# Cross-attention and a transformer block on eight cores: context keys, value tails and biases at other places in TensorE's queue, one softmax group subtracted ahead

## Chip, cores and metric

One Trainium2 chip, all 8 cores, each with one batch element of 128 tokens; the cores exchange nothing. The metric is the device time in microseconds of the slowest core.

## What is computed

`x` is 128 tokens of 160 per core, `ctx` 77 rows of 256. All in float32.

```python
# layer 0: 20 heads of 8
q, k, v = heads(x @ to_q_w), heads(ctx @ to_k_w), heads(ctx @ to_v_w)
x = merge(softmax(q @ k.T / sqrt(8)) @ v) @ to_out_w + to_out_b + x
# layer 1: 20 heads of 64, inner width 1280
n = layer_norm(x, g1, b1); x = x + attention(n, n,   wq1, wk1, wv1, wo1) + bo1
n = layer_norm(x, g2, b2); x = x + attention(n, ctx, wq2, wk2, wv2, wo2) + bo2
h = layer_norm(x, g3, b3) @ w1 + c1; a, gate = split(h)
x = (a * gelu(gate)) @ w2 + c2 + x
```

## The kernel before, in words

Everything is one tile of 128 tokens, and the program is straight-line code: for each engine a queue written out by hand (`_(pe)`, `_(act)`, `_(dve)`, `_(pool)`, and `_(sp)` for the loads), with semaphores between them. An instruction that waits holds up all behind it in its queue. The 8 PSUM banks are given out by `psum_places` (line 79): each bank has a list of named uses, `fills`/`is_filled` and `drains`/`is_drained` count them, and `free` lets PE wait until the use before was read out. 20 heads make 5 groups of 4 (`GROUPS`) for the softmax and 3 pairs of banks (`PAIRS`) for scores and outputs.

Layer 0 (PE lines 457 to 486): `scores0` of a group; on VectorE `maximum`, for groups in `SUBTRACTED` (1 and 3) also `subtract_maximum`, after which ScalarE's `exps` needs one exponential over 308 elements where other groups need four with a readout each, and VectorE a `sums`; `turn` transposes a group on PE, `turned` copies it out (groups 0, 2, 3 on VectorE, 1 and 4 on ScalarE). `heads0` multiplies with the values, `spread_reciprocals` and `turn_reciprocals` lay out the divisors, `divide_heads0` divides, and the output product (lines 484 and 486) adds to a bank that `residual` began with tokens and bias. The ten blocks of the context keys for the last attention (`context_keys`, banks `K2`) stand between these: blocks 0, 1 and 2 between the turns, 3 and 4 ahead of the output product, 5 to 8 behind it, 9 behind `turn_normalised(0)`.

`normalise` (VectorE, with one power on GpSimd) gives `z` and a scaled identity; `turn_normalised` multiplies them into 128 rows (`LT`) and the 32 remaining rows four times over (`LTT`), so that products with 160 rows are one of 128 rows (main) and one of 32 (tail), and four tails can use the array's four row groups side by side. `qk_tails` (line 392) does the tails of 20 blocks of queries and keys, six banks `P`; `qk_mains` the mains; `scores(1, pair)` the scores between them; `self_values` (line 434) tails and mains of the values in four parts of 320 columns, behind the scores. Then `turn(1, g)` each waits for GpSimd's `divide` (line 854), which waits for VectorE's `reciprocals`, which wait for ScalarE's exponentials. Behind `heads` and `output` the values of the context (`context_values`, banks `V2`, of 512, 512 and 256 columns, two chunks each) stand in the second normalisation (part 0, half of part 2) and between the turns of the last attention (part 1, the rest). After the last attention come `WARM_AFTER_A2` = 8 dummy products while VectorE normalises, then the feed-forward part, whose output bank is begun by a bias product between the mains and the last ten products (lines 546 to 550).

SP issues the loads in the order of lines 210 to 247; `second` (384 KB: value and output weights of layer 0 and the identity) is one load on one semaphore.

## Time and profile before

| | us |
|---|---|
| median of the 2 runs | 76.49 (75.95 and 77.03) |
| profiled execution, its own time | 75.91 |
| span of its slowest core, first to last instruction | 74.1 |
| spans of the eight cores | 73.0 to 74.1 |
| granted clock of TensorE, as a share of full, over the cores | 0.998 to 1.000 |

The rows below are of core 0, the slowest; times are us from the start of its span. The 1.8 us between the span and the execution's own time lie around the program. In a timeline row the first number is the start, the second the time to the end of the last of the merged instructions, `xN` how many there are, and a bracket tells for how long the engine was idle before and what released it. A float32 product is two PE instructions, a transpose one. Ends of matmuls are modelled; starts are better evidence.

### The profile page before, as it was taken

What the parts mean: (1) busy time and instruction counts of PE and PEld (TensorE: products, weight loads), DVE (VectorE), ACT (ScalarE), POOL (GpSimd) and SP (SyncE); (2) the same over time, 40 slices, a digit from 0 to 9 for tenths busy, and PEclk for the clock granted to TensorE, in tenths of its full rate; (3) what the DMA queues carried; (4) which work ended last, traced back from release to release, by engine and by line L of the source; (5) the groups of instructions that cost most, each with busy time, mean ns of one, the idle gap of its engine ahead of it and who ended that gap; (6) DMA issues with size and microseconds to landing.
All of it is one profiled execution on the core that took longest, in us unless ns stands there. A gap on an engine that the chain in (4) does not pass through costs nothing.

```text
span 74.1 us, 1691 instructions; the slowest of 8 cores (73.0 to 74.1 us)
## 1 busy us (share of the span) xinstructions
PE 67.2 (91%) x624; PEld 56.4 (76%) x624; DVE 32.5 (44%) x89; ACT 34.4 (46%) x141; POOL 16.6 (22%) x29
## 2 busy tenths in 40 slices
PE   4999789999999999999699999999598998989970
PEld 4996559969999998667399936998155897979950
DVE  2020896902830339689700074248478000370530
ACT  0602599521040339899437004016998638411800
POOL 7991000000202000558800022000464300020000
PEclk9999999999999999999999999999999999999999
DMA  0888999999999898997885000000000000000001
GB/s 8 251 149 238 273 333 285 301 280 311 253 181 271 262 272 251 339 303 157 200 280 165 0 0 0 0 0 0 0 0 9 0 0 0 9 0 0 0 0 44
DMA packets 6857, 10.06 MB, mean 136 GB/s; under 512 B 737, under 2 KB 5185, under 8 KB 6850
## 3 DMA queue, kind: packets, MB, share of 16 engines
q1 hardware_dynamic: 6656, 9.76, 48.3%
q10 hardware_dynamic: 194, 0.20, 0.8%
q8 instruction: 5, 0.08, 0.5%
q14 instruction: 2, 0.02, 0.1%
HBM read 9.87 MB, written 0.08 MB: 134 GB/s over the span
## 4 chain that ended last, share of the span: by engine, by line
PE 77%; ACT 8%; DVE 6%; POOL 4%; issue 2%
PE bank L256 26%; PE bank L390 13%; ACT probs L570 7%; PE bank L266 6%; PE bank L335 6%; PE bank L303 5%; PE bank L291 5%; POOL probs L858 4%; PE bank L314 3%; PE bank L273 2%; PE bank L422 2%; PE bank L402 2%; PE bank L549 2%; DVE nmax L677 2%; PE bank L443 2%
## 5 line engine op out<-in xcount | busy, mean ns | idle before, releaser
L570 ACT ACTIVATE probs<-bank,nmax 128x77 f32<-128x77 f32 (+1 forms) x52 | 16.9, 368 | 5.2 <-DVE nmax L677 5.1
L858 POOL TENSOR_TENSOR probs<-probs,recip 128x512 f32<-128x512 f32 (+1 forms) x10 | 8.6, 869 | 16.6 <-DVE recip L696 16.6
L570 ACT ACTIVATION_READ_ACCUMULATOR probs<-bank,nmax 128x1 f32 x52 | 12.1, 234 | 0.0
L303 PEld LDWEIGHTS bank<-second,probs 128*77 128x77 f32 (+1 forms) x60 | 6.7, 145 | 4.8 <-issue 4.5
L303 PE MATMUL bank<-second,probs 128*77 128x128 f32 (+1 forms) x60 | 8.7, 277 | 1.6 <-POOL probs L858 1.6
L390 PE MATMUL bank<-nT,w 128*128 128x128 f32 x80 | 10.0, 280 | 0.0
L677 DVE TENSOR_REDUCE nmax<-bank 128x4 f32<-128x308 f32 (+3 forms) x17 | 7.7, 496 | 4.5 <-PE bank L291 2.5
L390 PEld LDWEIGHTS bank<-nT,w 128*128 128x128 f32 x80 | 9.2, 192 | 0.5
L862 POOL TENSOR_TENSOR rstd<-mv,half 128x1 f32<-128x1 f32 x3 | 1.7, 551 | 27.3 <-DVE mv L749 27.3
L746 DVE BATCH_NORM_STATS2 stats<-bank 128x6 f32<-128x160 f32 x3 | 1.0, 332 | 14.3 <-PE bank L256 14.3
L256 PE MATMUL bank<-wo,oT 128*128 128x160 f32 x40 | 6.2, 306 | 0.3 <-ACT oT L601 0.3
L256 PEld LDWEIGHTS bank<-wo,oT 128*128 128x128 f32 x40 | 5.5, 190 | 0.8 <-ACT oT L601 0.5
L607 ACT ACTIVATE nT<-bank,vectors 128x128 f32<-128x128 f32 x3 | 1.4, 457 | 9.9 <-PE bank L256 9.9
L266 PE MATMUL bank<-zeros 128*128 128x128 f32 x28 | 4.9, 343 | 1.1 <-DVE zeros L663 1.1
L266 PEld LDWEIGHTS bank<-zeros 128*128 128x128 f32 x28 | 4.5, 251 | 1.1 <-DVE zeros L663 1.1
L291 PE MATMUL bank<-k,qT 64*128 64x128 f32 (+1 forms) x80 | 5.2, 278 | 0.1
L256 PE MATMUL bank<-wv,first_k 128*77 128x512 f32 (+1 forms) x12 | 5.2, 526 | 0.0
L256 PE MATMUL bank<-first_k,wk 128*128 128x96 f32 x40 | 5.1, 272 | 0.0
L291 PEld LDWEIGHTS bank<-k,qT 64*128 64x128 f32 x80 | 4.8, 187 | 0.5 <-issue 0.2
L256 PEld LDWEIGHTS bank<-first_k,wk 128*128 128x128 f32 x40 | 4.9, 192 | 0.0
L722 DVE COPY probs_t_ctx<-bank 77x512 f32<-77x512 f32 x6 | 4.0, 679 | 1.2 <-PE bank L303 1.2
L601 ACT ACTIVATE oT<-bank 128x512 f32<-128x512 f32 (+1 forms) x6 | 2.9, 524 | 2.2 <-PE bank L335 2.2
(103 smaller groups left out, 94.1 us busy)
## 6 DMA issues: line engine op xcount, KB each, us to landing
w<-in_w SPq DMA_DIRECT2D x5, 640.0 KB, 9.3
wo<-in_wo SPq DMA_DIRECT2D x2, 800.0 KB, 13.3
wk<-in_wk SPq DMA_DIRECT2D x2, 640.0 KB, 8.9
wv<-in_wv SPq DMA_DIRECT2D x1, 1280.0 KB, 19.0
w<-in_w SPq DMA_DIRECT2D x1, 400.0 KB, 7.0
second<-in_second SPq DMA_DIRECT2D x1, 384.0 KB, 6.9
first_k<-in_first_k SPq DMA_DIRECT2D x2, 128.0 KB, 2.9
tails_qk<-in_tails SPq DMA_DIRECT2D x4, 64.0 KB, 7.1
```

What stands on the lines that cost most here:

```text
L256: done = nc.tensor.matmul(dst, lhsT, rhs, start=first and k == 0, stop=last and k == len(terms) - 1)
L266: nc.tensor.matmul(banks[at][:, 0:TOK], zeros[:, :], zeros[:, :], start=True, stop=True)
L291: done = nc.tensor.matmul(bank("S", a, 2 * pair + odd)[:, n * keys:n * keys + keys], qT[rows, m, :], k[rows, m, :], start=True, stop=True)
L303: done = nc.tensor.transpose(dst[0:keys, j * TOK:j * TOK + TOK], probs[:, g, j * keys:j * keys + keys], ident)
L314: done = nc.tensor.matmul(dst[r:r + 32, c:c + TOK], v0[:, 20 * HD0 * g + 4 * HD0 * j:20 * HD0 * g + 4 * HD0 * (j + 1)], probs_t[0][:, g, j ...
L335: done = nc.tensor.matmul(dst[r:r + 64, n * TOK:n * TOK + TOK], v[:, h * HD1:h * HD1 + HD1], probs_t[a][:, g, j * TOK:j * TOK + TOK], star ...
L390: return nc.tensor.matmul(dst[:, n * TOK:n * TOK + TOK], w1[:, w, col:col + 128], nT[:, :], start=False, stop=last)
L570: done = nc.scalar.activation(probs[:, g, c], bank("S", a, tile)[:, j * keys:j * keys + keys], ACT.Exp, bias=nmax[:, a, g, first + j:first ...
L601: nc.scalar.activation(oT[:, blocks[0]:blocks[-1] + 1, :], bank("AV", a, pair)[:, 0:len(blocks) * TOK].rearrange("p (m t) -> p m t", t=TOK ...
L677: done = nc.vector.tensor_reduce(nmax[:, a, g, first:first + n], bank("S", a, tile)[:, 0:n * keys].rearrange("p (j n) -> p j n", n=keys), ...
L722: nc.vector.tensor_copy(probs_t[a][0:keys, g, :], bank("T", a, g)[0:keys, :]).then_inc(*drains("T", a, g))
L858: nc.gpsimd.tensor_tensor(p, p, recip[:, a, g, :].unsqueeze(2).broadcast_to([128, 4, keys]), ALU.mult).then_inc(norm_done, 1)
```

## The change

- Layer 0: group 4 is subtracted ahead too. ScalarE copies turned groups 0, 1, 3 and 4, VectorE group 2. No context keys before the output product; the bias product stands behind the last turn. `turn(0, 0)` stands ahead of the scores of group 4.
- The visit: `qkv_tails` does the value tails (512, 512 and 256 columns, row groups 1 to 3) between four blocks of queries and keys in row group 0, and the last two tiles of queries and keys share one bank, so `P` has five banks and VectorE reads the last one in two instructions with one release. `self_values` has only mains, in three parts.
- Group 4 of the self-attention is divided on VectorE (`norm_done_dve`); turned group 3 is copied on ScalarE.
- Context keys: blocks 0 to 4 in the first normalisation, 5 to 9 in the second (line 45 is as before). Context values: all behind the scores of the last attention. `turn(2, 4)` ahead of `output(2, 0)`.
- The bias of the last bank stands behind 7 dummy products instead of ahead of the last ten products.
- Loads: `second` in three parts, identity first, with `x` ahead of the output weights of layer 0; the two halves of the keys' weights, the values' tails and the output weights of the self-attention change places. Banks are given out anew in `psum_places`.

```diff
-V1N = INNER // 4
+V1N = VN
...
-WARM_UP, WARM_AFTER_A2 = 6, 8
-
-
-SUBTRACTED = ((0, 1), (0, 3))
+WARM_UP, WARM_AFTER_A2 = 6, 7
+
+
+SUBTRACTED = ((0, 1), (0, 3), (0, 4))
...
-QK_TILES = (("Q", 0, 4, 0, 0), ("K", 0, 4, 1, 0), ("Q", 4, 4, 2, 0), ("K", 4, 4, 3, 0), ("Q", 8, 2, 0, 512), ("K", 8, 2, 1, 512))
+QK_TILES = ((0, 0, "Q", 0, 4, 0, 0), (1, 0, "K", 0, 4, 1, 0), (2, 0, "Q", 4, 4, 2, 0), (3, 0, "K", 4, 4, 3, 0), (4, 0, "Q", 8, 2, 0, 512), (4, 2, "K", 8, 2, 0, 768))
...
+        def normalised_group(a, g):
+
+            return (norm_done_dve, 1) if (a, g) == (1, GROUPS - 1) else (norm_done, nth(a - 1, g) - (a == 2))
...
+            width = sum(SECOND.values())
+            for n, (a, b) in enumerate(((width - SECOND["ident"], width), (0, SECOND["wv0"]), (SECOND["wv0"], width - SECOND["ident"]))):
+                if n == 2:
+                    sp.dma_start(x_in[:, :], d["x"]).then_inc(ld_x, 16)
+                sp.dma_start(second[:, a:b], d["second"][:, a:b]).then_inc(ld_second[n], 16)
...
-            load_keys(0)
-            load_keys(1)
-            sp.dma_start(x_in[:, :], d["x"]).then_inc(ld_x, 16)
             sp.dma_start(vectors[:, :], d["vectors"]).then_inc(ld_vectors, 16)
             for j, kind in ((WQ1, "Q"), (WK1, "K")):
-                for _, first, count, r, col in (tile for tile in QK_TILES if tile[0] == kind):
+                for _, _, _, first, count, r, col in (tile for tile in QK_TILES if tile[2] == kind):
                     load_tail(j, tails_qk, r, col, 128 * first, 128 * count)
-                load_w1(j)
-            for n in range(4):
-                load_tail(WV1, tails_v, n, 0, n * V1N, V1N)
+            load_w1(WQ1)
+            load_keys(0)
+            for n, (col, width) in enumerate(V1N):
+                load_tail(WV1, tails_v, n + 1, 0, col, width)
+            load_w1(WK1)
             load_w1(WV1)
             sp.dma_start(bias_rows[:, :, :].rearrange("p k n -> p (k n)"), d["bias"][DIM:3 * DIM].partition_broadcast(128)).then_inc(ld_bias_rows, 16)
+            load_keys(1)
+            sp.dma_start(wv2[:, :, :], d["wv2"].rearrange("(c p) n -> p c n", p=128)).then_inc(ld_wv2, 16)
...
+                for m in range(4):
+                    for tile in QK_TILES[0:4]:
+                        block(tile, m)
+
+                pe.wait_ge(ld_tail[WV1], 16 * TAIL_LOADS[WV1])
+                block(QK_TILES[4], 0)
+                for n, (_, width) in enumerate(V1N):
+                    free("V1", n)
+                    nc.tensor.matmul(bank("V1", n)[:, 0:width], ntail[row_group(n + 1), :], tails_v[row_group(n + 1), 0:width], start=True, stop=False)
+                block(QK_TILES[4], 1)
+                block(QK_TILES[5], 0)
+                block(QK_TILES[5], 1)
...
+            pe.wait_ge(ld_wv0, 16)
             products(bank("CV")[0:CTX, 0:DIM], [(ctxT[:, c, 0:CTX], wv0[:, c, :]) for c in range(2)]).then_inc(*fills("CV"))
+            pe.wait_ge(ld_ident, 16)
+            turn(0, 0)
             pe.wait_ge(*is_drained("CKT"))
             pe.wait_ge(*is_drained("CQT"))
             scores0(GROUPS - 1)
-            turn(0, 0)
             turn(0, 1)
-            context_keys(range(0, 2))
             turn(0, 2)
             turn(0, 3)
-            context_keys(range(2, 3))
             turn(0, 4)
+            bias0()
             pe.wait_ge(*is_drained("CV"))
             free("AV", 0, 0)
             heads0((0, 1, 2))
             turn_reciprocals()
             heads0((3, 4)).then_inc(*fills("AV", 0, 0))
             residual(0)
-            context_keys(range(3, 5))
+            pe.wait_ge(ld_wo0, 16)
             pe.wait_ge(divided0, 1)
             products(bank("OUT", 0)[:, 0:DIM], [(o0[:, :], wo0)], False, False)
             pe.wait_ge(*is_drained("AV", 0, 0))
             products(bank("OUT", 0)[:, 0:DIM], [(o0_tail[:, :], wo0_tail)], False, True).then_inc(*fills("OUT", 0))
-            context_keys(range(5, 9))
+            context_keys(range(0, 4))
             turn_normalised(0)
-            context_keys(range(9, MB))
-
-            qk_tails()
+            context_keys(range(4, 5))
+
+            qkv_tails()
             qk_mains(0)
             qk_mains(1)
             qk_mains(2)
             scores(1, 0)
             qk_mains(3)
             qk_mains(4)
-            qk_mains(5)
             scores(1, 1)
             scores(1, 2)
-            self_values(range(4))
+            self_values(0)
+            self_values(1)
+            self_values(2)
             turn(1, 0)
             turn(1, 1)
             turn(1, 2)
@@ -509,32 +527,35 @@
                 heads(1, pair)
             for pair in range(PAIRS):
                 output(1, pair)
-            context_values(0)
+            context_keys(range(5, 9))
             turn_normalised(1)
-            context_values(2, (0,))
+            context_keys(range(9, MB))
 
             ten_tails(WQ2, 1, "Q2", tails_q2)
             for n in range(len(TEN_TILES)):
                 ten_mains(WQ2, 1, "Q2", n, 0)
             for pair in range(PAIRS):
                 scores(2, pair)
-            context_values(1, (0,))
+            context_values(0)
             turn(2, 0)
-            context_values(1, (1,))
+            context_values(1)
             turn(2, 1)
-            context_values(2, (1,))
             turn(2, 2)
+            context_values(2)
             heads(2, 0)
             turn(2, 3)
             residual(2)
+            turn(2, 4)
             output(2, 0)
-            turn(2, 4)
             heads(2, 1)
             heads(2, 2)
             output(2, 1)
             output(2, 2)
             pe.wait_ge(*is_drained("AV", 2, 0))
             warm(WARM_AFTER_A2, place[("AV", 2, 0)][0])
+            pe.wait_ge(ones_ready, 1)
+            free("F2")
+            products(bank("F2")[:, 0:DIM], [(ones[:, :], bias[:, 3 * DIM:4 * DIM])], True, False)
             turn_normalised(2)
 
 
@@ -542,8 +563,6 @@
             for n in (0, 2, 1, 3):
                 ten_mains(WFF, 2, "F", n, FB)
             pe.wait_ge(ld_w2, 16)
-            free("F2")
-            products(bank("F2")[:, 0:DIM], [(ones[:, :], bias[:, 3 * DIM:4 * DIM])], True, False)
             for c in range(FB):
                 pe.wait_ge(gated_done, c + 1)
                 done = nc.tensor.matmul(bank("F2")[:, 0:DIM], gated[:, c, :], w2[:, c, :], start=False, stop=(c == FB - 1))
@@ -620,26 +639,28 @@
             exps(0, 2)
             exps(0, 3)
             exps(0, 4)
+            turned(0, 0)
             turned(0, 1)
+            turned(0, 3)
             turned(0, 4)
             act.wait_ge(*is_filled("RT"))
             nc.scalar.activation(spread_t[:, :], bank("RT")[:, 0:TOK], ACT.Copy)
             nc.scalar.activation(spread_t_tail[:, :], bank("RT")[0:TAIL, TOK:2 * TOK], ACT.Copy).then_inc(*drains("RT"))
+
+            normalised(0)
             context_keys(0)
-
-            normalised(0)
-            context_keys(1)
             queries("P", 0, slice(0, 4))
             queries("P", 2, slice(4, 8))
             for g in range(GROUPS):
                 exps(1, g)
             turned(1, 2)
+            turned(1, 3)
             turned(1, 4)
             for pair in range(PAIRS):
                 heads(1, pair)
 
             normalised(1)
-            context_values(0)
+            context_keys(1)
             queries("Q2", 1, slice(3, 5))
             for g in range(GROUPS):
                 exps(2, g)
@@ -730,9 +751,21 @@
                 dve.wait_ge(*is_filled("P", n))
                 nc.vector.tensor_copy(k1[:, blocks, :], bank("P", n)[:, 0:(blocks.stop - blocks.start) * TOK].rearrange("p (m n) -> p m n", n=TOK)).then_inc(*drains("P", n))
 
+            def last_queries_and_keys():
+                dve.wait_ge(*is_filled("P", 4))
+                nc.vector.tensor_scalar(qT[:, 8:MB, :], bank("P", 4)[:, 0:2 * TOK].rearrange("p (m t) -> p m t", t=TOK), HD1 ** -0.5, None, ALU.mult)
+                nc.vector.tensor_copy(k1[:, 8:MB, :], bank("P", 4)[:, 2 * TOK:4 * TOK].rearrange("p (m n) -> p m n", n=TOK)).then_inc(*drains("P", 4))
+
             def self_values(n):
+                col, width = V1N[n]
                 dve.wait_ge(*is_filled("V1", n))
-                nc.vector.tensor_copy(v1[:, n * V1N:n * V1N + V1N], bank("V1", n)[:, 0:V1N]).then_inc(*drains("V1", n))
+                nc.vector.tensor_copy(v1[:, col:col + width], bank("V1", n)[:, 0:width]).then_inc(*drains("V1", n))
+
+            def divide(a, g):
+                keys = KEYS[a]
+                dve.wait_ge(recip_done, nth(a - 1, g))
+                p = probs[:, g, 0:4 * keys].rearrange("p (j n) -> p j n", n=keys)
+                nc.vector.tensor_tensor(p, p, recip[:, a, g, :].unsqueeze(2).broadcast_to([128, 4, keys]), ALU.mult).then_inc(norm_done_dve, 1)
 
             def context_values(n):
                 col, width = VN[n]
@@ -753,7 +786,7 @@
                                         mv[:, k, 0:1], None, ALU.subtract)
                 dve.wait_ge(rstd_done, k + 1)
                 if k == 0:
-                    dve.wait_ge(ld_second, 16)
+                    dve.wait_ge(ld_ident, 16)
                 nc.vector.tensor_scalar(scaling[:, :], ident, rstd[:, k, :], None, ALU.mult).then_inc(z_done, 1)
                 nc.vector.tensor_copy(xb[:, k + 1, :], x).then_inc(*drains("OUT", k))
 
@@ -776,10 +809,9 @@
                     dve.wait_ge(*is_filled("CKT"))
                     mask_keys("CKT", row_group(3), k0_tail)
             sums(0, 1)
-            turned(0, 0)
             turned(0, 2)
             sums(0, 3)
-            turned(0, 3)
+            sums(0, 4)
             spread_reciprocals()
             divide_heads0()
             normalise(0)
@@ -789,42 +821,40 @@
             maximum(1, 0)
             maximum(1, 1)
             self_keys(3, slice(4, 8))
-            queries("P", 4, slice(8, 10))
-            self_keys(5, slice(8, 10))
+            last_queries_and_keys()
             reciprocals(1, 0)
             maximum(1, 2)
             maximum(1, 3)
             reciprocals(1, 1)
             maximum(1, 4)
             self_values(0)
+            reciprocals(1, 2)
             self_values(1)
-            reciprocals(1, 2)
             self_values(2)
             reciprocals(1, 3)
-            self_values(3)
             turned(1, 0)
             reciprocals(1, 4)
+            divide(1, 4)
             turned(1, 1)
-            turned(1, 3)
             normalise(1)
             normalised_tail(1)
 
             queries("Q2", 0, slice(0, 3))
             queries("Q2", 2, slice(5, 8))
             queries("Q2", 3, slice(8, 10))
-            for g in range(GROUPS):
+            for g in range(GROUPS - 1):
                 maximum(2, g)
-                if (2, g) in SUBTRACTED:
-                    subtract_maximum(2, g)
             reciprocals(2, 0)
+            maximum(2, GROUPS - 1)
             reciprocals(2, 1)
+            context_values(0)
             turned(2, 0)
             reciprocals(2, 2)
+            reciprocals(2, 3)
             context_values(1)
-            reciprocals(2, 3)
             turned(2, 1)
+            reciprocals(2, 4)
             turned(2, 2)
-            reciprocals(2, 4)
             normalise(2)
             normalised_tail(2)
 
@@ -869,7 +899,7 @@
 
             rstd_of(0)
             add_bias(1)
-            for g in range(GROUPS):
+            for g in range(GROUPS - 1):
                 divide(1, g)
             rstd_of(1)
             add_bias(2)
```

## Rows read from the trace of the kernel before

**Rows 1.** The page, part 1: busy time and share of each engine.
```profile
PE 67.2 (91%) x624; PEld 56.4 (76%) x624; DVE 32.5 (44%) x89; ACT 34.4 (46%) x141; POOL 16.6 (22%) x29
```

**Rows 2.** The chain that ended last, in order of time: start us, us, what.
```profile
33.70 3.05 POOL probs L858 x3
...
50.76 5.02 ACT probs L570 x32
...
70.10 0.27 PE bank L256 x2
```

**Rows 3.** Timeline of PE, 9 to 24 us: start us, us, operation, output and inputs.
```profile
14.00 1.07 PE L314 MATMUL bank<-probs_t_ctx,v 128*32 128x128 f32 x24
...
15.49 1.07 PE L314 MATMUL bank<-probs_t_ctx,v 128*32 128x128 f32 x16
...
16.87 0.43 PE L256 MATMUL bank<-bias,ones 128*128 128x160 f32 x2
17.14 1.03 PE L256 MATMUL bank<-first_k,wk 128*128 128x96 f32 x8
18.00 0.46 PE L256 MATMUL bank<-second,o 128*128 128x160 f32 x2
...
21.51 1.61 PE L402 MATMUL bank<-ntail,tails_qk 32*128 32x128 f32 x40
23.05 1.16 PE L390 MATMUL bank<-nT,w 128*128 128x128 f32 x8
```

**Rows 4.** Timeline of DVE (VectorE), 8 to 20 us.
```profile
10.47 0.48 DVE L683 TENSOR_TENSOR probs<-bank,nmax 128x308 f32<-128x308 f32 x1
...
12.88 0.69 DVE L722 COPY probs_t_ctx<-bank 77x512 f32<-77x512 f32 x1 [0.57 <-PE bank L303]
...
14.47 0.26 DVE L704 RECIPROCAL recip<-total 128x20 f32<-128x20 f32 x1
...
16.68 0.29 DVE L713 TENSOR_TENSOR o<-bank,spread_t 128x128 f32<-128x128 f32 x1 [1.67 <-PE bank L314]
```

**Rows 5.** Timeline of ACT (ScalarE), 8 to 16 us.
```profile
11.30 0.47 ACT L564 ACTIVATE probs<-probs 128x308 f32<-128x308 f32 x1
11.65 0.34 ACT L570 ACTIVATE probs<-bank,nmax 128x77 f32<-128x77 f32 x1
...
12.85 0.60 ACT L585 ACTIVATE probs_t_ctx<-bank 77x512 f32<-77x512 f32 x1
```

**Rows 6.** The page, part 2: what the DMA moved in each of 40 slices.
```profile
GB/s 8 251 149 238 273 333 285 301 280 311 253 181 271 262 272 251 339 303 157 200 280 165 0 0 0 0 0 0 0 0 9 0 0 0 9 0 0 0 0 44
```

**Rows 7.** Timeline of PE in two short windows, from 22.70 and from 31.47.
```profile
22.48 0.64 PE L402 MATMUL bank<-ntail,tails_qk 32*128 32x128 f32 x8
...
31.25 0.48 PE L440 MATMUL bank<-tails_v,ntail 32*128 32x320 f32 x4
```

**Rows 8.** Timeline of PE, 29 to 43 us.
```profile
30.91 0.82 PE L440 MATMUL bank<-tails_v,ntail 32*128 32x320 f32 x8
...
36.88 0.63 PE L303 MATMUL bank<-second,probs 128*128 128x128 f32 x4 [0.37 <-POOL probs L858]
```

**Rows 9.** Timeline of DVE, 29 to 39 us.
```profile
35.39 0.18 DVE L696 RECIPROCAL recip<-total 128x4 f32<-128x4 f32 x1
```

**Rows 10.** Timeline of PE, 50 to 63 us.
```profile
51.48 1.08 PE L256 MATMUL bank<-wv,first_k 128*77 128x512 f32 x2
53.46 0.63 PE L303 MATMUL bank<-second,probs 128*77 128x128 f32 x4 [0.89 <-POOL probs L858]
53.93 1.02 PE L256 MATMUL bank<-wv,first_k 128*77 128x512 f32 x2
54.79 0.60 PE L303 MATMUL bank<-second,probs 128*77 128x128 f32 x4
...
56.80 1.09 PE L335 MATMUL bank<-probs_t_ctx,v 128*64 128x128 f32 x16 [0.34 <-DVE probs_t_ctx L722]
```

**Rows 11.** Timeline of DVE, 66 us to the end.
```profile
69.33 1.49 DVE L835 SCALAR_TENSOR_TENSOR qT<-bank,vectors,qT 128x128 f32<-128x128 f32 x5 [2.65 <-PE bank L390]
```

108 lines of the change are left out of this document (49 added, 59 removed).

## Prediction

> **What bounds the kernel now.** I read the page first, then the chain of waits in order of time, then each engine's timeline around the edited places. By the page TensorE (PE) has something to do for 91% of the span [rows 1], each other engine for under half of it. The chain says where PE is really the one that is late: it runs through PE nearly throughout and leaves it only for short runs, of which two matter here, GpSimd's three divisions at 33.70 and ScalarE's exponentials at 50.76 [rows 2]. The reader is to see two things. Independent PE work (context keys, context values, tails, biases) costs its full time where it stands in PE's queue on a stretch where PE is late, and nothing where PE waits. The change is mostly a reshuffle of such work, so I follow four stages: layer 0, the visit for queries, keys and values, the last attention, the end. The clock was granted in full (0.998 to 1.000 on every core), and no step here gives it a reason to change.
>
> **Layer 0 up to its output product.** Now: heads of groups 0 to 2 at 14.00, heads of 3 and 4 at 15.49 behind the turned reciprocals, the bias at 16.87, two blocks of context keys at 17.14, and only at 18.00 the output product [rows 3]. VectorE started dividing the heads at 16.68 and took 0.29 for the part that the product waits for [rows 4]. So PE was late by its own queue: 0.86 of keys and 0.27 of bias stood ahead.
> After: VectorE runs as now up to the maximum of group 4, which follows the subtraction of 10.47 and ends at 11.34. That group's scores now stand behind the turn of group 0, some 0.4 later than now, about 10.7, still in time. The third subtraction adds 0.48 [rows 4], to 11.86. On ScalarE group 4 becomes one instruction of 0.47, as that at 11.30, in place of the four that start at 11.65 and end where the copy at 12.85 starts: 11.90 to 12.37 [rows 5]. Then it copies four turned groups instead of two, 0.60 each, starting some 0.49 apart (an estimate: the instruction at 11.30 overlaps the one behind it by 0.12 too): they end at 12.87, 13.35, 13.83 and 14.3. VectorE sheds two copies of 0.69 and gains a sum that I price as the subtraction, 0.48: its reciprocals start at 13.66 instead of 14.47, and their spread is ready at 14.2 [rows 4]. No keys stand between PE's turns any more, so group 1's copy sets the heads: 13.45 instead of 14.00. From there as now to the second heads: 1.37 (15.49 less 14.00 is 1.49, of which 0.12 was a wait for the spread reciprocals), so 14.82. VectorE's division follows at the distance of now, 1.19: 16.01, ends 16.30. With 0.12 for the signal the output product starts at 16.42 instead of 18.00, **1.58 earlier**.
> Bounds: if the chain ahead doesn't move, the division ends at 16.97 as now and the product starts at 17.09, 0.9 earlier; if ScalarE's copies were not late at all, 1.8. I take 1.58, since all its durations but the spacing have rows of their own form.
> Behind the output product stand four blocks of keys and one behind the turn of the normalised rows, as many as now: 0. The load in three parts puts the identity and the value weights earlier; the values' product is not late now, so that is worth 0. The reordered bulk loads: by bytes the self-attention's output weights, now behind the context values' weights, are complete after 7.0 MB; the page's rates, summed over slices of 1.85 us, reach that in slice 16, by 29.6 [rows 6], and they are needed after 37. The first part of the context keys' weights is complete after 2.6 MB, by 13, needed at 17.2. Cost 0, with 4 us of slack at the least.
>
> **The visit.** Now 40 instructions from 21.51, main products at 23.05 [rows 3]. They run in waves, one instruction in each row group that has work; the last eight, two groups wide, start from 22.48 [rows 7], so the 32 ahead took eight waves of 0.12 and these eight 0.57 up to the main products. The values' eight instructions of 320 columns at 30.91 [rows 8] go four at a time: the last four start at 31.25 [rows 7], 0.34 behind the first.
> After: up to 22.48 as now; then 512 columns of values in each of two row groups, 256 in a third and four blocks of 128 in the fourth. 512 columns instead of 320 make 0.34 into 0.50 (192 columns at 0.43 for 512, below), and with the step to full-array products two waves take 1.07. If row group 0's last three blocks start only with the values' second wave, 0.50 + 6 x 0.12 = 1.2. Instead of 0.57: the main products start 0.5 to 0.65 later, I take **0.6 late**, and scores, maxima and ScalarE's twenty exponentials move with them. What the values' tails leave free at 30.91 (0.75 of PE) lies beside those exponentials: worth 0.
> The division of group 4 moves from GpSimd (three in 3.05, ending 36.75 [rows 2]; PE takes up the turn at 36.88 [rows 8]) to VectorE, behind its own reciprocal at 35.39, which took 0.18 [rows 9]. No such division on VectorE is in the trace. Below it is the subtraction of 308 elements, 0.48; above it GpSimd's 1.0. Scaled by elements from the copy of 512, 0.69, I take 0.69: ready at 36.29, PE at 36.40, **0.48 earlier** (0.15 to 0.7). The copy of turned group 1 is queued behind it on VectorE and ends at 37.0, and the next heads wait for that copy; PE has 0.75 of other work until then, so it is just hidden. Stage: +0.12, from -0.1 to +0.5.
>
> **Keys in the second normalisation.** Eight products of keys stand where four wide ones of values stood: 16 x 0.12 = 1.9 for 4 x 0.43 = 1.7, beside VectorE's normalisation of 1.6 to 1.7. The end moves by 0 to 0.1, and the piece behind the turn is 0.1 shorter: 0.
>
> **Last attention.** Values that stood in normalisations now stand between its turns. PE comes free for them at 51.48; a turn takes 0.47 (53.46 to 53.93) and two products of 512 columns 0.86 (53.93 to 54.79) [rows 10]. After: 1.72, turn, 1.72, turn, turn, 0.86 for 256 columns in two chunks: 5.7, so the heads start at 57.15 instead of 56.80, where they wait for a copy now [rows 10]. Behind them the order changes but not the amount, and a break of 0.14 in front of the output product goes. **0.21 late**, from 0 (the values fill PE's waits whole) to 0.5 (VectorE, with one more wide copy, hands on the reciprocals late). Exponentials: unmoved.
>
> **End.** The bias product of the last bank, 0.27, leaves the chain [rows 2]. PE's ten last products then run at 0.28 a pair behind VectorE's five gated blocks, 0.30 apart from 69.33, the last ready at 70.82 [rows 11] and needed at 71.05: still in time. The bias now stands among the dummy products, of which one (0.23) goes: **0.23 earlier** (0 to 0.27).
>
> **Sum.** -1.58 + 0.12 + 0 + 0.21 - 0.23 = -1.48; from the profiled execution's 75.91 that is 74.4. Two of the three executions known of before lie at 75.9, one at 77.03, so the median shown, 76.49, is 0.58 above the profiled one. I allow 0.2 for executions such as the third: **74.6 us**. Own range of this forecast: 74.0 to 75.1.
>
> **Rivals.** (a) The visit in order. If a product's second pass must start ahead of its neighbour's first, the values block one another: 0.12 + 3 x 0.43, then 0.5 for the last blocks, 1.9 instead of 1.2. Main products 1.3 late, 74.6 + 0.7: 75.3. Against it: four tails at line 440 start together, the next four 0.34 later [rows 7]. For it: there all four were equal, here lengths differ. Chance 0.15. The Trainium skill (TensorE: Matmul & The Clock Gate, Part 3: Packing small matmuls) has matmuls start and end strictly in program order, only weight loads being pulled ahead; read with both passes of a product standing together, that rule gives this rival, and the waves of now don't agree with it.
> (b) Layer 0's chain doesn't shorten: ScalarE's four copies and VectorE's added work make the heads as late as now, and only keys and bias go: 0.9 instead of 1.58, 75.3. For it: both engines are busy nearly throughout 8 to 12. Against: VectorE had 0.57 idle ahead of its copy at 12.88 [rows 4]. Chance 0.13.
> (c) The other side. The values' tails run one after another beside nothing: 1280 columns in two passes 2.15, four blocks 0.92, together 3.07 instead of 0.57. Main products 2.5 late, stage +2.0: 75.91 - 1.58 + 2.0 + 0.21 - 0.23 = 76.3. It decides from a visit 2.1 longer than now. Against it: the tails at line 440 took 0.82 where one after another they would take over 2. Chance 0.04.
> (d) More than forecast: the visit costs 0.4 and the last attention nothing: 73.9 to 74.0. For it: PE waited 0.89 and 0.34 in the last attention [rows 10]. Chance 0.13.
>
> **How the numbers follow.** The forecast holds 0.55. About 2%, 1.5 us, is what a measurement of this kernel can tell from no change, and the sum lies on that bound: of the 0.55 somewhat over half is beyond it, with all of (d): 0.43 faster. The rest of it with (a) and (b): 0.53 within 2%. (c): 0.04 slower. The range of 73.8 to 75.7 leaves out (c) and the ends of (b) and (d).
>
> **What would show it.** Right: layer 0's output product near 16.4, at VectorE's division, no keys ahead of it; main products 2.1 to 2.2 behind the visit's start, not 1.54; group 4's turn released by VectorE; the last attention's heads without a wait; no bias product at the end. Wrong: heads of layer 0 not before 13.9, a visit over 2.6, a wait for a DMA behind 9 us, a lower granted clock.

## The result, and the profile after

Over 11 executions of the changed kernel and 10 of the kernel before, the medians are 75.44 us (74.65 to 78.38) and 77.0 us (75.91 to 79.7); the ratio of the two, taken over the executions that no slow die disturbed, is 0.9845 with a 95% interval of 0.9777 to 0.9914. That is 1.55% faster, clear of no change; as the interval reaches to 2.2%, it doesn't settle on which side of 2% the change lies. The forecast said 74.6, from -1.48 on the profiled execution and 0.2 for the others: 2.5% below the median shown then. The measured 75.44 lies above its own range of 74.0 to 75.1. A second set of 6 executions gave 0.9851 (0.9777 to 0.9925).

The profiled execution took 74.79; its slowest core is core 4 (before: core 0). The page's first part and the chain in order of time, next to [rows 1, 2]:

```profile
PE 66.7 (91%) x618; PEld 56.1 (77%) x618; DVE 32.7 (45%) x89; ACT 34.7 (48%) x136; POOL 15.6 (21%) x28
```

```profile
7.90 1.35 ACT probs L589 x7
...
22.04 2.88 PE bank L400 x24
...
34.71 0.70 DVE probs L768
...
50.21 1.87 PE bank L267 x4
```

GpSimd's divisions are gone from the chain. In their place stand VectorE's one division at 34.71 and, new, the first value products of the last attention at 50.21. The 5.02 of exponentials that began at 50.76 are no longer on it: there PE itself is late now.

Because the cores don't start their work at the same time, I compare stages. The table has the median over eight cores of the time between two starts, each read in that core's timeline; on cores that no late transfer held up these agree to 0.2 or better.

| from, to | before | after | predicted | measured |
|---|---|---|---|---|
| VectorE's first maximum, first heads of layer 0 | 6.35 | 6.08 | -0.55 | -0.27 |
| heads, output product of layer 0 | 4.00 | 2.99 | -1.03 | -1.01 |
| output product, visit | 3.50 | 3.53 | 0 | +0.03 |
| visit, main products | 1.54 | 1.98 | +0.60 | +0.44 |
| main products, residual product of the self-attention | 14.30 | 14.03 | -0.48 | -0.27 |
| that, values of the last attention | 14.13 | 14.12 | 0 | 0 |
| values, heads of the last attention | 5.33 | 5.94 | +0.35 | +0.61 |
| heads, third normalisation | 7.29 | 7.14 | -0.14 | -0.15 |
| that, last ten products | 6.12 | 5.84 | -0.23 | -0.28 |
| sum | | | -1.48 | -0.90 |

Layer 0 in PE's timeline, core 4, answering to [rows 3]:

```profile
12.86 0.44 PE L267 MATMUL bank<-bias,ones 128*128 128x160 f32 x2
13.47 1.07 PE L325 MATMUL bank<-probs_t_ctx,v 128*32 128x128 f32 x24 [0.17 <-issue]
...
14.84 1.07 PE L325 MATMUL bank<-probs_t_ctx,v 128*32 128x128 f32 x16
15.84 0.54 PE L267 MATMUL bank<-x_in,second 128*128 128x160 f32 x2
16.46 0.51 PE L267 MATMUL bank<-second,o 128*128 128x160 f32 x2
```

No keys stand ahead of the output product at 16.46 and PE waits for VectorE, whose part of the division starts at 16.03. VectorE and ScalarE, answering to [rows 4, 5]:

```profile
10.76 0.48 DVE L698 TENSOR_REDUCE nmax<-bank 128x4 f32<-128x308 f32 x1
11.28 0.48 DVE L704 TENSOR_TENSOR probs<-bank,nmax 128x308 f32<-128x308 f32 x1
...
13.62 0.28 DVE L725 RECIPROCAL recip<-total 128x20 f32<-128x20 f32 x1
...
16.03 0.29 DVE L734 TENSOR_TENSOR o<-bank,spread_t 128x128 f32<-128x128 f32 x1 [1.85 <-PE bank L325]
```

```profile
11.79 0.46 ACT L583 ACTIVATE probs<-probs 128x308 f32<-128x308 f32 x1 [0.28 <-DVE probs L704]
12.15 2.03 ACT L604 ACTIVATE probs_t_ctx<-bank 77x512 f32<-77x512 f32 x4
```

The four copies start (2.03 - 0.60) / 3 = 0.48 apart, as estimated. The maximum of group 4 starts 3.37 after the first (7.39 on this core) instead of the 3.22 of before: its scores were not quite in time.

The visit in PE's timeline, answering to [rows 3, 7]. Line 411 is queries and keys, 422 the value tails, 400 the first main product; several lines run at once:

```profile
19.99 1.26 PE L411 MATMUL bank<-ntail,tails_qk 32*128 32x128 f32 x33
21.00 0.60 PE L422 MATMUL bank<-tails_v,ntail 32*128 32x512 f32 x3
21.10 0.38 PE L411 MATMUL bank<-ntail,tails_qk 32*128 32x128 f32 x2
...
21.32 0.27 PE L411 MATMUL bank<-ntail,tails_qk 32*128 32x128 f32 x1
21.43 0.59 PE L422 MATMUL bank<-tails_v,ntail 32*128 32x512 f32 x2
21.44 0.60 PE L411 MATMUL bank<-ntail,tails_qk 32*128 32x128 f32 x4
21.97 1.27 PE L400 MATMUL bank<-nT,w 128*128 128x128 f32 x9
```

The reader is to see that line 411 goes on every 0.11 us while the 512 columns of line 422 take 0.43 a pass: a row group with short products doesn't wait for the others. The reader is also to see that both end together: the last pass of line 411 starts at 21.77 (the last of the four from 21.44), the second passes of the 512 columns at 21.43, so both are done near 21.87. Each of these row groups has 1024 columns to take, eight passes of 128 or two of 512.

The last turn of the self-attention and the last attention on PE, answering to [rows 8, 10], then VectorE in the last attention:

```profile
35.55 0.63 PE L314 MATMUL bank<-second,probs 128*128 128x128 f32 x4 [0.38 <-DVE probs L768]
...
50.14 1.94 PE L267 MATMUL bank<-wv,first_k 128*77 128x512 f32 x4
51.92 0.60 PE L314 MATMUL bank<-second,probs 128*77 128x128 f32 x4
52.35 1.88 PE L267 MATMUL bank<-wv,first_k 128*77 128x512 f32 x4
54.07 1.04 PE L314 MATMUL bank<-second,probs 128*77 128x128 f32 x8
54.95 1.03 PE L267 MATMUL bank<-wv,first_k 128*77 128x256 f32 x4
56.08 1.09 PE L345 MATMUL bank<-probs_t_ctx,v 128*64 128x128 f32 x16
```

```profile
54.46 0.18 DVE L717 RECIPROCAL recip<-total 128x4 f32<-128x4 f32 x1 [0.91 <-ACT probs L589]
54.56 0.67 DVE L774 COPY v<-bank 77x512 f32<-77x512 f32 x1
55.15 0.68 DVE L743 COPY probs_t_ctx<-bank 77x512 f32<-77x512 f32 x1
```

The heads at 56.08 need the copy of turned group 1, which is queued behind the value copy and ends at 55.83; PE's own work ends at about 55.8. Both limits lie there, and a start behind a copy comes 0.25 later.

### The profile page after: what moved, and what is told of

Its sections match the earlier page's. It is cut to its first block, busy times and chain, and to the rows that moved or that the text cites. A ratio compares the mean times of both kernels' runs of the same rounds, so it can differ in the third digit from the quotient of the medians.

```text
span 73.0 us, 1668 instructions; the slowest of 8 cores (72.3 to 73.0 us)
## 1 busy us (share of the span) xinstructions
PE 66.7 (91%) x618; PEld 56.1 (77%) x618; DVE 32.7 (45%) x89; ACT 34.7 (48%) x136; POOL 15.6 (21%) x28
## 3 DMA queue, kind: packets, MB, share of 16 engines
HBM read 9.87 MB, written 0.08 MB: 136 GB/s over the span
## 4 chain that ended last, share of the span: by engine, by line
PE 82%; ACT 9%; DVE 4%; issue 1%
PE bank L267 29%; PE bank L400 13%; PE bank L314 8%; ACT probs L589 8%; PE bank L302 7%; PE bank L277 6%; PE bank L345 6%; PE bank L325 3%; PE bank L445 2%; PE bank L411 2%; PE bank L284 2%; PE bank L568 2%; DVE nmax L698 2%; DVE probs L768 1%; ACT oT L620 1%
## 5 line engine op out<-in xcount | busy, mean ns | idle before, releaser
L589 ACT ACTIVATE probs<-bank,nmax 128x77 f32<-128x77 f32 (+1 forms) x48 | 15.7, 370 | 5.0 <-DVE nmax L698 5.0
L589 ACT ACTIVATION_READ_ACCUMULATOR probs<-bank,nmax 128x1 f32 x48 | 11.2, 234 | 0.0
L888 POOL TENSOR_TENSOR probs<-probs,recip 128x308 f32<-128x308 f32 (+1 forms) x9 | 7.7, 851 | 15.3 <-DVE recip L717 15.1
L608 ACT ACTIVATE qT<-bank 128x512 f32<-128x512 f32 (+1 forms) x3 | 1.6, 526 | 5.5 <-PE bank L400 5.5
## 6 DMA issues: line engine op xcount, KB each, us to landing
wv<-in_wv SPq DMA_DIRECT2D x1, 1280.0 KB, 17.1
```

What stands on the lines that cost most here:

```text
L589: done = nc.scalar.activation(probs[:, g, c], bank("S", a, tile)[:, j * keys:j * keys + keys], ACT.Exp, bias=nmax[:, a, g, first + j:first ...
L888: nc.gpsimd.tensor_tensor(p, p, recip[:, a, g, :].unsqueeze(2).broadcast_to([128, 4, keys]), ALU.mult).then_inc(norm_done, 1)
```

## The experiments

All start from the changed kernel, except e11. "Stage" is a row of the table above. Where no other line shows a number, it is the median over eight cores of that row.

**Again.** No edit.

> The changed kernel once more, unedited, so that the three below are compared with it on one chip: ratio to the kernel before 0.984 to 0.990. Stages as in its first profile: 6.08 to the first heads, 2.99 to the output product, visit 1.98, values to heads of the last attention 5.94.

Measured: 75.48 us, 0.9851 (0.9777 to 0.9925); stages 6.08, 3.00, 1.98, 5.94. It is the base for the last two kernels.

**e2: two groups subtracted in layer 0.**

```diff
-SUBTRACTED = ((0, 1), (0, 3), (0, 4))
+SUBTRACTED = ((0, 1), (0, 3))
...
# scalar queue
-            turned(0, 0)
             turned(0, 1)
-            turned(0, 3)
             turned(0, 4)
# vector queue
             sums(0, 1)
+            turned(0, 0)
             turned(0, 2)
             sums(0, 3)
-            sums(0, 4)
+            turned(0, 3)
```

> The changed kernel with only groups 1 and 3 of layer 0 subtracted ahead and the copies of turned groups 0 and 3 on VectorE again; the keys stay where the change put them. Theory (third subtraction lets the heads start earlier, 0.2 to 0.3 us of layer 0's gain): first maximum to first heads 6.3 instead of 6.08, heads to output product 2.99 to 3.2. Rival (the keys alone made all of it): 6.08 and 2.99 as in the changed kernel, or less.

Measured: first maximum to heads 6.33, heads to output product 2.99. So the third subtraction with its copies is worth 0.25, nearly that stage's whole gain, and all other edits ahead of the heads, the removed keys among them, are worth 0.02.

**e3: two blocks of keys ahead of the output product.**

```diff
             residual(0)
+            context_keys(range(0, 2))
             pe.wait_ge(ld_wo0, 16)
...
-            context_keys(range(0, 4))
+            context_keys(range(2, 4))
```

> The changed kernel with two of the first five blocks of context keys ahead of layer 0's output product again, two behind it. Theory (their 0.86 us stood on the chain, less the 0.2 that TensorE waits for VectorE now): heads to output product 3.6 to 3.7 instead of 2.99; behind it TensorE waits for VectorE's normalisation, so the visit starts 0.6 to 0.7 later too. Rival (TensorE waits for VectorE anyway and the keys are hidden): 2.99 to 3.1.

Measured: 3.61 on four cores (median 3.65) instead of 2.99: 0.62 of the 0.86 was on the chain. The other four took longer, up to 4.70. Core 0 of this kernel, PE's timeline:

```profile
15.60 0.54 PE L267 MATMUL bank<-x_in,second 128*128 128x160 f32 x2
16.99 1.10 PE L267 MATMUL bank<-first_k,wk 128*128 128x96 f32 x8 [0.84 <-DMA wk<-in_wk]
17.93 0.46 PE L267 MATMUL bank<-second,o 128*128 128x160 f32 x2
```

A transfer that I had ruled out: the keys' weights, now loaded behind the query weights, land only near 17 there. In the changed kernel they are needed at 17.1, so the margin is thin; its core 2, which was early, waited 0.3 for them, and in e9 below, with the same loads, two cores waited 0.3 and 1.0. The time of this run, 77.81 us, says nothing of the keys: two of its cores ran the stage behind the residual product at a granted clock of 0.81, in 15.8 and 16.0 instead of 14.12.

**e4: value tails out of the visit.** The three value products go ahead of `self_values(0)` again; the rest of the visit stays.

```diff
 def qkv_tails():
-                pe.wait_ge(ld_tail[WV1], 16 * TAIL_LOADS[WV1])
...
-                for n, (_, width) in enumerate(V1N):
-                    free("V1", n)
-                    nc.tensor.matmul(bank("V1", n)[:, 0:width], ntail[row_group(n + 1), :], ...)
...
             scores(1, 2)
+            pe.wait_ge(ld_tail[WV1], 16 * TAIL_LOADS[WV1])
+            for n, (_, width) in enumerate(V1N):
+                free("V1", n)
+                nc.tensor.matmul(bank("V1", n)[:, 0:width], ntail[row_group(n + 1), :], ...)
             self_values(0)
```

> The changed kernel with the value tails out of the visit, back behind the scores and ahead of the values' main products; queries and keys 8 and 9 keep their one bank and one row group. Theory 1 (the four blocks of queries and keys in one row group, eight passes of 0.115 in a row, make the visit as long as the value tails do): the visit stays at 1.9 to 2.0 us up to the main products, where it was 1.54 before the change. Rival (as predicted, the value tails set its length): 1.5 to 1.6. Either way the value tails cost 0.7 to 1.1 at their late place, and the heads of the self-attention start at most 0.2 later if ScalarE's exponentials set that stage.

Measured: visit 1.98, unchanged. In PE's timeline of its core 5 the visit is one line, and the main products behind it another:

```profile
18.99 2.05 PE L411 MATMUL bank<-ntail,tails_qk 32*128 32x128 f32 x40
20.97 2.94 PE L400 MATMUL bank<-nT,w 128*128 128x128 f32 x24
```

Without the values the same 40 instructions still take 1.98. Of the longer visit nothing is due to the value tails alone. The late tails cost 0.17 from the first wide maximum to the residual product (10.03 for 9.86). From the first main product on it is less, 14.12 for 14.03, as the median core of the changed kernel comes to that maximum 0.08 later (4.17 for 4.09, lost at the first score products). Cores of the changed kernel without that delay took 13.85 to 13.93, and against them the late tails cost 0.2 to 0.3.

**e9: the visit as before.** e4 with the last queries and keys in two banks and two row groups; the scores' waits and VectorE's reads of the two banks go with it and are left out below.

```diff
-... (4, 0, "Q", 8, 2, 0, 512), (4, 2, "K", 8, 2, 0, 768))
+... (4, 0, "Q", 8, 2, 0, 512), (5, 0, "K", 8, 2, 1, 512))
...
-        ((2, 4, 6, 7, 5), [("P", n) for n in range(5)])
+        ((2, 4, 6, 7, 5, 3), [("P", n) for n in range(6)])
...
-                block(QK_TILES[4], 1)
                 block(QK_TILES[5], 0)
+                block(QK_TILES[4], 1)
                 block(QK_TILES[5], 1)
```

> The changed kernel with queries 8 and 9 and keys 8 and 9 in two banks and two row groups as before the change, and the value tails late, in three parts. Theory (the visit is long because four blocks stand in one row group): 1.54 up to the main products instead of 1.98; from the first wide maximum to the residual product 10.03, as with late tails alone; in sum 0.27 less than the changed kernel between visit and residual. Rival (the tails' new order or the bank costs it): 1.9 or more.

Measured: visit 1.54, 10.03 from maximum to residual product. Core 1:

```profile
19.73 1.61 PE L411 MATMUL bank<-ntail,tails_qk 32*128 32x128 f32 x40
21.27 2.94 PE L400 MATMUL bank<-nT,w 128*128 128x128 f32 x24
```

So the four blocks in one row group, eight passes of 0.11, are enough to add the 0.44; once they are there, the value tails ride beside them for nothing. The opposite case, value tails in the visit with the four blocks in two row groups, was not run. By the rows of the visit it would gain nothing either (an estimate): the values' own two passes start at 21.00 and 21.43 and end with the blocks. From the start of the visit to the residual product the medians are 1.54 + 14.12 = 15.66 here and 1.98 + 14.03 = 16.01 in the changed kernel, so the two moves together cost 0.35; on cores without the delay of 0.08 they cost 0.17 to 0.25.

**e5: group 4 divided on GpSimd.**

```diff
-            return (norm_done_dve, 1) if (a, g) == (1, GROUPS - 1) else (norm_done, nth(a - 1, g) - (a == 2))
+            return (norm_done, nth(a - 1, g))
...
# vector queue
             reciprocals(1, 4)
-            divide(1, 4)
# gpsimd queue
-            for g in range(GROUPS - 1):
+            for g in range(GROUPS):
                 divide(1, g)
```

> The changed kernel with group 4 of the self-attention divided on GpSimd again. Theory (the predicted term: 0.48 us, from a division of 0.69 on VectorE against 1.04 on GpSimd and its later start): from the first wide maximum to the product with the residual rows 10.25 to 10.35 instead of 9.86. Rival (the division's place is no gain, as VectorE's copy of group 1 waits behind it): 9.86 to 9.95.

Measured: 10.25 instead of 9.86, so the division's place gives 0.39. Core 4, PE's timeline, to be held against the wait of 0.38 at 35.55 above:

```profile
35.67 0.63 PE L314 MATMUL bank<-second,probs 128*128 128x128 f32 x4 [0.77 <-POOL probs L887]
```

**e6: the copy of the turned group first.**

```diff
             reciprocals(2, 3)
-            context_values(1)
             turned(2, 1)
+            context_values(1)
```

> The changed kernel with VectorE's copy of turned group 1 in the last attention ahead of its copy of the second part of the values. Theory (the last attention's first heads wait for that copy, which stands behind a copy of 0.6): TensorE's values' products to first heads 5.94 before, 5.7 to 5.8 now, where TensorE's own 5.71 of work sets it. Rival (TensorE's work alone sets it already): 5.94, no change.

Measured: 5.77 instead of 5.94, where PE's own 5.71 of products and turns sets it.

**e7: the last values in the gaps of the self-attention.**

```diff
             turn(1, 2)
+            context_values(2, (0,))
             turn(1, 3)
+            context_values(2, (1,))
             turn(1, 4)
...
             turn(2, 2)
-            context_values(2)
             heads(2, 0)
# scalar queue: context_values(2) taken out; vector queue:
             turned(1, 1)
+            context_values(2)
```

`context_values` takes the two chunks apart again, as before the change, and the part gets bank 1; both are left out here.

> The changed kernel with the last 256 columns of context values (0.86 us of TensorE) moved from the last attention to ahead of the turns of groups 3 and 4 in the self-attention, where TensorE waits 0.52 and 0.38, and copied by VectorE. Theory (after the last turn but two, the last attention's heads wait for VectorE's copy as much as for TensorE): the moved products cost 0.0 to 0.15 where they go and free only 0.1 where they stood: 5.8 to 5.9 instead of 5.94. Rival (my prediction's sum: TensorE's work alone sets that stage): 5.1 to 5.2.

Measured: 9.87 in the self-attention, so 0.86 of PE work went in for nothing; 5.94 in the last attention, so it gave nothing either. The copy still held the heads there: taking away the limit that isn't the last one gains nothing.

**e8: three edits.** e6 and e7 together, and the first half of the keys' weights loaded ahead of the query weights.

```diff
-            load_w1(WQ1)
             load_keys(0)
+            load_w1(WQ1)
```

> The changed kernel with three edits: those values in the self-attention's gaps, VectorE's copy of turned group 1 ahead of the values' copy, and the first half of the context keys' weights loaded ahead of the query weights. Theory: with copy and products both out of the way the last attention's heads start at 5.1 to 5.4 behind its values instead of 5.94, 0.5 to 0.8 us earlier; no core waits for the keys' weights behind layer 0's output product, as one core did for 0.3; ratio to the kernel before 0.976 to 0.982. Rival (the reciprocal of group 4 or a later copy becomes the limit): 5.6 or more, ratio as the changed kernel's.

Measured: 5.51, no core waits for the keys' weights; 75.12 us, ratio 0.9796 (0.9705 to 0.9886). The theory's 5.1 to 5.4 was missed. Its core 4:

```profile
54.34 1.04 PE L314 MATMUL bank<-second,probs 128*77 128x128 f32 x8
55.91 1.09 PE L345 MATMUL bank<-probs_t_ctx,v 128*64 128x128 f32 x16 [0.54 <-DVE probs_t_ctx L746]
```

PE is done with the turns and waits 0.54 for the copy, which can't begin before group 1 is turned behind the second 1.72 of values. By its stages it is 0.43 faster than the changed kernel; by times the intervals of the two overlap.

**e10: four edits.** e8 with e9's visit.

> The three edits and the visit as before the change (two row groups for the last queries and keys, value tails late). Theory: the visit gives 0.44 and the late tails take 0.17, so 0.27 less than with three edits, ratio 0.972 to 0.979. Rival (tails and values now both stand in the self-attention's gaps and overflow them): TensorE reaches the last turn later and the two come out within 0.1 of each other.

Measured: visit 1.54, but 10.35 from maximum to residual product instead of 9.86: the rival. The late tails and the moved values overflow the gaps of the self-attention. From the first main product on that is 14.44 for 14.04 in e8: 0.40 given back for 0.44. 75.78 us, ratio 0.9837 (0.9777 to 0.9897).

**e1 and e12: one load of layer 0's weights again.**

```diff
-            for n, (a, b) in enumerate(...):
-                if n == 2:
-                    sp.dma_start(x_in[:, :], d["x"]).then_inc(ld_x, 16)
-                sp.dma_start(second[:, a:b], d["second"][:, a:b]).then_inc(ld_second[n], 16)
+            sp.dma_start(second[:, :], d["second"]).then_inc(ld_ident, 16)
+            sp.dma_start(x_in[:, :], d["x"]).then_inc(ld_x, 16)
```

> The changed kernel, but with layer 0's value and output weights and the identity as one load again, ahead of the tokens. Theory 1 (the split load matters on the cores where the one load lands late): on some cores TensorE waits 0.4 to 1.7 us for it ahead of the values' product, as three cores did before the change, and from VectorE's first maximum to the first heads those cores take 6.5 to 7.3 us instead of 6.08; the slowest of eight cores is 0.2 to 0.6 us later, time ratio to the kernel before about 0.990. Rival (my prediction: the load is hidden, worth 0): 6.08 on all cores and the ratio of the changed kernel, 0.9845.

> The same kernel as e1_one_load, once more, since its four executions all lay at 77.2 to 80.7 us with one core at a lower granted clock. Theory 1 (those were chance: a stall of TensorE that comes with any load order): most executions now at 75.0 to 76.0 and ratio 0.983 to 0.992, as the changed kernel. Rival (this load order brings the stall): again nearly all above 77, with a TensorE wait of over 1 us for nothing that the profile shows between 20 and 45 us on some core.

Measured: first maximum to heads 6.08 on all cores both times, though PE waited 0.4 to 0.7 for the load on four of them in e1 and 0.2 to 0.8 on five in e12: it reads as if PE, with the keys gone from between the turns, has that time to spare, which was not tried by itself. From heads to output product both took 2.91 instead of 2.99, and up to the visit 12.54 instead of 12.60, on every core: with its extra waits the split load costs 0.06 there. Times decide nothing. In three of e1's four executions, of 78.34 to 80.67 us, one core was 3 to 6 longer than the rest at a mean clock of 0.978; only one of the three has a trace, and it shows a pause (below). The fourth took 77.15. The repetition's five lay at 75.1 to 78.25. Whether this load order brings the pause more often stays open.

**e11: the kernel before, with the load in three parts.**

```diff
-            sp.dma_start(second[:, :], d["second"]).then_inc(ld_second, 16)
+            width = sum(SECOND.values())
+            for n, (a, b) in enumerate(((width - SECOND["ident"], width), (0, SECOND["wv0"]), (SECOND["wv0"], width - SECOND["ident"]))):
+                sp.dma_start(second[:, a:b], d["second"][:, a:b]).then_inc((ld_ident, ld_wv0, ld_wo0)[n], 16)
...
```

> The kernel before the change with one edit: the load of layer 0's value and output weights and identity in three parts, identity first. Theory (on some cores the one load lands so late that layer 0's scores and turns wait, which my prediction took as worth 0): first maximum to first heads 6.35 on all eight cores, where before it was 6.35 on four and 6.7 to 7.4 on the others; the slowest core's time 0.1 to 0.5 us less, ratio 0.994 to 0.999. Rival (hidden): the same spread of 6.35 to 7.4, ratio 1.000.

Measured: first maximum to heads 6.34 to 6.35 on five cores, 6.43 on two, 7.04 on one; ratio 0.9986 (0.995 to 1.0022): not to be told from nothing. The one slow core waited 0.8 for the value weights and 0.3 for the keys' weights.

## Why the prediction was right in most of its mechanisms and wrong in its size

The steps that failed are three terms of the sum: the heads of layer 0 (-0.55, measured -0.27), the self-attention behind the main products (-0.48, measured -0.27) and the heads of the last attention (+0.35, measured +0.61). Together they are 0.75 less gain than forecast. The visit, 0.16 cheaper than forecast, made good a part of it.

- **Layer 0, keys and bias off the chain: right.** From heads to output product 2.99 for a predicted 2.97, and VectorE's division 1.19 behind the second heads. e3 puts a price of 0.62 on two blocks.
- **Layer 0, heads earlier: the step that failed first.** "Group 1's copy sets the heads: 13.45 instead of 14.00" is 0.55; measured 0.27. Two links of the chain were taken too tight. The scores of group 4 were "still in time": they were 0.15 late, behind the turn of group 0. And the copy that ended at 12.15 + 0.48 + 0.60 = 13.23 was followed by the heads at 13.47, where I had allowed 0.1. The third subtraction itself is worth 0.25 (e2).
- **The visit: the size near, the cause half of it.** Predicted +0.6, measured +0.44, with the values' two waves as the bound at 0.50 each; a pass of 512 columns measured 0.43. e4 and e9 show a second bound that ends at the same time, the eight passes of four blocks in one row group, which the text had only behind the values' first wave. Taking the values out again gained nothing. The rival (a) is refuted by the visit's rows: the next block of line 411 makes its two passes at 21.21 (the second of the two from 21.10) and 21.32, ahead of the second pass of the 512-column products, which precede it in the program, at 21.43. The Trainium skill (TensorE: Matmul & The Clock Gate, Part 3) has matmuls start strictly in program order; these rows don't agree with that once a float32 product is two passes.
- **Division on VectorE: right in kind, and the second term that failed.** 0.69 long as predicted; worth 0.39 by e5 for 0.48. Between main and residual product the stage gained 0.27 where 0.48 was forecast: 0.35 behind the first wide maximum (9.86 for 10.21), less the 0.08 lost ahead of it (4.17 for 4.09). The value tails out of that stage, which the text took as worth 0, are worth 0.09 to 0.27 by e4, so with the division's 0.39 something else in the stage costs about 0.2; which of the edits it is was not tried. That visit and division together, +0.17, are near the +0.12 of the text is luck: one miss of 0.16 and one of 0.21 against each other.
- **Last attention: the third step that failed.** "So the heads start at 57.15": PE's sum of 5.7 was right, but the copy of turned group 1 stands behind a new wide copy on VectorE, ends when PE's own work does (55.83 and about 55.8), and the heads start 0.25 behind it. I had named that copy's queue only as the end of the range. 0.61 for 0.35, and at the third normalisation +0.46 for +0.21. e6 gets 0.17 of it back with one swap.
- **End: right**, 0.28 for 0.23.
- **Loads: worth 0 by the medians, wrong in its argument.** "Complete by 13": e3, e9 and core 2 of the changed kernel show the keys' weights landing at 16 to 17.3. The sign set for being wrong, a wait for a DMA behind 9 us, did come: 0.3 on core 2, up to 1.0 in e9. The one load, taken as "not late now", had held back three cores of the kernel before, as below. A sum of bytes over the rates of the old profile is no landing time once the order changes.
- **From the sum to the time.** The stages give -0.90, the profiled spans -1.1 (74.1 to 73.0), the medians of last starts over eight cores -1.17: before the change three cores had waited for the one load and were 0.4 to 1.0 late at the heads, such as core 2, whose line is

```profile
8.67 0.74 PE L256 MATMUL bank<-second,first_k 128*77 128x160 f32 x4 [1.74 <-DMA second<-in_second]
```

  The 0.2 allowed for slower executions was too little: the median of ten executions before lies 1.09 above the profiled one, that of the changed kernel 0.65 above its own. So 75.44 against 74.6 is 0.6 too much of gain and 0.45 too little of that distance, less what the three cores gave. The chances had a change within 2%, where the measured 1.55% lies, as the likelier (0.53), while the single number stood for 2.5%: two forecasts that didn't agree with each other.

## What to carry to other kernels

Independent work on the engine that is late costs its full time, but moving it pays only up to the next limit, and in the stages tried here that lay up to 0.3 us behind. Follow the queue of the engine that hands over, link by link; here PE's next start came 0.14 us behind the end of a division on VectorE (16.32 to 16.46) and 0.25 behind that of a copy (55.83 to 56.08). Where two limits lie close together, an edit that removes the lesser one shows nothing (e7), one that removes the greater shows a little (e6, 0.17), and both together show the gain (e8, 0.43). In packed 32-row products add up the columns of all passes in each row group, and look for the largest sum: here eight passes of 128 and two of 512 columns took the same time side by side.

## What the runs showed of the hardware

Row groups of the array advance on their own: with passes of 0.43 in two groups a third went on every 0.11 (rows of the visit), and eight passes of 128 columns in one group took as long with three value products beside them as without (1.98 and 1.98).

In some executions PE stands still in the middle of a run of products, with nothing in the profile's semaphores releasing it. On core 0 of e1 it idled 1.69 us, up to 27.26, behind the second of sixteen score products. The windows of that core, whose seventh number behind the stretch is the granted clock:

```profile
22.00:25.00 3.00, 3.00 (x29) 2.81 (x25) 0.69 (x1) 0.60 (x1) 0.52 (x1) 1.00 0.96 274
25.00:29.00 4.00, 2.31 (x19) 1.81 (x17) 0.27 (x1) 0.60 (x1) 0.00 (x0) 0.82 1.00 230
29.00:35.00 6.00, 6.00 (x44) 5.03 (x45) 4.55 (x12) 4.17 (x23) 1.58 (x2) 0.84 1.04 310
35.00:45.00 10.00, 8.90 (x86) 7.59 (x85) 3.83 (x10) 6.17 (x24) 2.57 (x3) 1.00 0.29 92
```

The 0.82 and 0.84 are averages: after the pause the granted clock was 0.50, that is 1.2 GHz, for 3.4 us, from about 27.5 to 31, and then whole again; the stretch from the main products to the first wide maximum took 6.55 instead of 4.17. Pauses up to 1.48 (core 0 of e9) left the clock at 1.00. A lower clock also came without a pause: 0.81 for some 15 us on core 4 of e12.

The pause keeps to one place of PE's program. Over all fifteen traces, 120 cores, it stands, wherever it occurs, behind the 208th of PE's product instructions: the second score product in most, the eighth in e4, e9 and e10, where six instructions less stand ahead of the scores. And it goes with a transfer that the profile lists apart from the loads, on a queue of its own; in e1 the page has it as

```profile
q8 instruction: 5, 0.08, 0.5%
```

These are five packets of 16 KB in each core. On 13 cores the starts of the two products at that place lay 0.38 us or more apart. There the first packet started only 0.4 to 1.9 ahead of the 208th product (on core 0 of e1 at 24.86, with the product at 25.29), and PE went on 1.2 to 1.5 us after the packet was done (0.83 once). On the 107 others it started 2.2 to 7.1 ahead and was done at least 1.1 ahead, and the two starts lay 0.18 apart at most. So PE waits there for its next instructions when this packet comes late, as far as times can tell; what makes it late was not tried. In the kernel before and in e11 none of 16 cores paused, in the 13 traces of the changed kernel and its variants 13 of 104. Such pauses, a clock of 0.81 and late loads are each 0.3 to 2 us on a single core, and the slowest core makes the time: single executions of one kernel differ by more than this change is worth.
